# Transposes inside the attention slots moved from TensorE to DMA, with other references, bank plan and orders, in an eight-core attention and feed-forward kernel

### Which function is being tuned?

```python
x = x + _layernorm(attn(_layernorm(x), ...))          # x: 8 x 2048 x 1024
x = x + _layernorm(ffn(_layernorm(x), ...))

# attn: 16 heads of 64
xn = layernorm(x) * ln_g + ln_b
w = sigmoid(xn @ Wx @ Ww + bw);  k = xn @ Wk;  v = xn @ Wv;  r = sigmoid(xn @ Wr)
def step(state, inp):                                 # over the 2048 positions
    state = (1.0 - wt)[..., None] * state + kt[..., None] * vt[..., None, :]
    out = einsum('bhd,bhde->bhe', rt, state)
y = outs @ Wo

# ffn: weights as int32 codes, dequantised per group of 128 rows
y = silu(layernorm(x) @ w1 + fc1_bias)                # 1024 -> 4096
z = y @ w2 + fc2_bias                                 # 4096 -> 1024
return x + 0.5 * z
```

### What does the change do?

The transposes of the normalised input for chunks 5 to 15 and of the scaled keys for all slots become DMA transposes from SBUF to SBUF, issued by SyncE; the scaling by gamma and beta then works in place. The keys are scaled against two references, in the middle of each half of the chunk, in place of four, so the constant matrix has 324 columns in place of 454 and VectorE does two multiplications per half of the heads in place of four. PSUM banks are given by a plan; the first decay block of a slot takes the bank of the state matmul. The residual sum (vector_u) stands behind the second pev; slots 0, 1 and 14 have their work in another order; GpSimd now casts all of Wo.

```diff
-KT_OFF = [0, 32, 96, 192]
-KT_SZ = [32, 64, 96, 128]
-R_C = 320
+K1_C = 64
+R_C = 192
...
-NE = 454
+NE = 324
...
-PRE = [("K", i) for i in range(8)] + [("Z", i) for i in range(2)] + [("R", i) for i in range(4)]
+PRE = [("K", i) for i in range(8)] + [("Z", i) for i in range(2)] + [("R", i) for i in range(2)]
...
     if s == 0:
-        blks = [("Z", 2), ("Z", 3), ("V", 0), ("V", 1), ("R", 6), ("R", 7)]
-    else:
-        blks = [("V", 2 * s), ("V", 2 * s + 1)]
+        return [[("R", 3)], [("R", 4)], [("R", 5)], [("V", 0), ("V", 1)], [("Z", 2)], [("Z", 3)],
+                [], []]
+    blks = [("V", 2 * s), ("V", 2 * s + 1)]
...
+    if s == 1:
+        blks += [("R", 6), ("R", 7)]
...
+BANK = {blk: n % 4 for n, blk in enumerate(PRE + LEAD[0] + [b for pt in FILL[0] for b in pt])}
+for _s in range(1, NCH):
+    BANK.update(zip(LEAD[_s], (0, 1)))
+    BANK.update(zip([b for pt in FILL[_s] for b in pt],
+                    (2, 3, 4, 2, 3, 2, 3, 2) if _s < NCH - 1 else (2, 3, 2, 3, 0, 1)))
...
-DQ_N = [0] + [3] * 11 + [4] * 3 + [3]
+DQ_N = [0, 2] + [3] * 9 + [4] * 4 + [3]
...
         for s in range(NCH):
+            for c in XT[s]:
+                if s:
+                    xn_transpose(e, c)
...
                 fx_load(e, 0)
...
+            if 0 < s < NCH - 1:
+                k_transpose(e, s)
             for t in DQ[s][:1]:
                 dq_store(e, t)
...
+            if s == 14:
+                w1_load(e, 1)
...
+    def xn_transpose(e, c):
+        p, t0 = c // 2, 128 * (c % 2)
+        e.wait_ge(s_xn, c + 1)
+        if p >= 3:
+            e.wait_ge(s_mm["V"], 4 * (p - 2))
+        e.dma_start_transpose(out=xn_fm[p % 3][:, :, t0:t0 + 128],
+                              in_=xn_tm[:, :]).then_inc(d_xt, 16)
+
+    def k_transpose(e, c):
+        e.wait_ge(s_kt, 4 * (c + 1))
+        if c:
+            e.wait_ge(s_sa, c)
+        e.dma_start_transpose(out=khtm[:, :].rearrange("q (k f) -> q k f", k=KSL),
+                              in_=kt3[:, :, :].rearrange("q k t -> q (k t)")).then_inc(d_kh, 16)
...
         for i in range(NSUB):
-            sr = KT_SZ[i]
+            sr = W * (i + 1)
+            kh = ktil if i < 2 else kt3
...
-    def tensor_kT(e, c):
-
-        if XT[c]:
-            e.wait_ge(s_xnf, XT[c][0] + 1)
-        elif c:
-            e.wait_ge(s_S, c)
-        for k in range(KSL):
-            ins = e.transpose(tbb[:, 128 * k:128 * (k + 1)], ktil[:, k, 192:320], idn[:, :])
-        ins.then_inc(s_tk, 1)
-
     def tensor_sadd(e, c):
-        e.wait_ge(s_kh, c + 1)
+        e.wait_ge(d_kh, 16 * (c + 1))
+        if c:
+            e.wait_ge(s_S, c)
+            e.wait_ge(s_sp, 2 * c + 3)
+        else:
+            e.wait_ge(s_xnf, 5)
...
-        for i in range(NSUB):
-            e.tensor_mul(out=ktil[:, a:b, KT_OFF[i]:KT_OFF[i] + KT_SZ[i]],
-                         in0=kfm[p % 2][:, a:b, t0:t0 + KT_SZ[i]],
-                         in1=Ec[:, a:b, KT_OFF[i]:KT_OFF[i] + KT_SZ[i]]).then_inc(s_kt, 1)
+        for h, kh in enumerate((ktil, kt3)):
+            n = 64 * (h + 1)
+            e.tensor_mul(out=kh[:, a:b, :], in0=kfm[p % 2][:, a:b, t0:t0 + n],
+                         in1=Ec[:, a:b, K1_C * h:K1_C * h + n]).then_inc(s_kt, 1)
...
         vector_kt(e, s, 0)
+        if s > 1:
+            dequant()
+        vector_kt(e, s, 1)
+        fill(2)
+        vector_pe(e, s, 0)
+        if s:
+            fill(3)
+        for c in XT[s]:
+            vector_xnf(e, c)
+        fill(4)
+        vector_pe(e, s, 1)
+        fill(5)
         if s:
             vector_u(e, s - 1)
...
-            e.tensor_copy(out=khtm[:, :], in_=tbb[:, :]).then_inc(s_kh, 1)
-        dequant(3)
+        dequant(4 if s < 13 else 2)
         if s + 1 < NCH:
             vector_state(e, s)
+        dequant(4)
```

More of the change, by code:

```diff
@@ L24 @@
 NCH = T // L
-KT_OFF = [0, 32, 96, 192]
-KT_SZ = [32, 64, 96, 128]
-R_C = 320
-DEL_C = 448
-EPS_C = 449
-ES_C = 450
-NE = 454
-EST = 456
+K1_C = 64
+R_C = 192
+DEL_C = 320
+EPS_C = 321
+ES_C = 322
+NE = 324
+EST = 324
 def build_constants():
     ind = np.triu(np.ones((L, L), np.float32))
-    zero = np.zeros(L, np.float32)
     U = np.zeros((L, NE), np.float32)
-    for i in range(NSUB):
[L42 to L45, removed]
+    for h in range(2):
+        ref = ind[:, 64 * h + 31]
+        for s in range(64 * (h + 1)):
+            U[:, K1_C * h + s] = ind[:, s] - ref
+        for t in range(64 * h, 64 * (h + 1)):
             U[:, R_C + t] = ref - ind[:, t]
-        U[:, ES_C + i] = -ref
+        U[:, ES_C + h] = -ref
     U[:, DEL_C] = -ind[:, 127]
@@ L75 @@
     FILL[NCH - 1][3 + _i] = [("F", _i)]
-LEAD = [[("O", 2 * s - 2), ("O", 2 * s - 1)] if s else [("R", 4), ("R", 5)] for s in range(NCH)]
+LEAD = [[("O", 2 * s - 2), ("O", 2 * s - 1)] if s else [("R", 2)] for s in range(NCH)]
 ORDER = list(PRE)
@@ L81 @@
 ORDER += [("O", 2 * NCH - 2), ("O", 2 * NCH - 1)]
-BLK_N = {blk: n for n, blk in enumerate(ORDER)}
+BANK = {blk: n % 4 for n, blk in enumerate(PRE + LEAD[0] + [b for pt in FILL[0] for b in pt])}
[3 more added lines that the diff above has]
+                    (2, 3, 4, 2, 3, 2, 3, 2) if _s < NCH - 1 else (2, 3, 2, 3, 0, 1)))
+BANK.update({("O", 2 * NCH - 2): 2, ("O", 2 * NCH - 1): 3})
+PREV, _last = {}, {}
+for _b in ORDER:
+    if BANK[_b] < 4:
+        PREV[_b] = _last.get(BANK[_b])
+    _last[BANK[_b]] = _b
 NPB = 4
+NW0 = 27
 NDQ = 48
@@ L160, in build @@
         Eb.append(sb(f"Eb{i}", [128, KSL, EST], BF16))
-    ktil = sb("ktil", [128, KSL, 320], BF16)
+    ktil = sb("ktil", [128, KSL, 64], BF16)
+    kt3 = sb("kt3", [128, KSL, 128], BF16)
     rtil = sb("rtil", [128, KSL, 128], BF16)
@@ L166, in build @@
     xn_fm = [None] * 3
+    at[0] = max(at[0], hbase + 28672)
     xn_fm[1] = sb("xn_fm1", [128, KSL, 256], BF16)
@@ L236, in build @@
     mbanks = [up[:, 0:512], up[:, 512:1024], op, tb] + pb
+    pb.append(tb)
     f1b = [up[:, 0:512], up[:, 512:1024], op]
@@ L246, in build @@
     s_init, s_bw = sem("s_init"), sem("s_bw")
-    s_ck, s_cw, s_cp, s_co = sem("s_ck"), sem("s_cw"), sem("s_cp"), sem("s_co")
+    s_ck, s_cw, s_cp = sem("s_ck"), sem("s_cw"), sem("s_cp")
     s_Mmm, s_Mev = sem("s_Mmm"), sem("s_Mev")
@@ L261, in build @@
     s_P, s_pe, s_PV, s_y = sem("s_P"), sem("s_pe"), sem("s_PV"), sem("s_y")
-    s_tk, s_kh, s_sa, s_Sa, s_Sd, s_S = (sem("s_tk"), sem("s_kh"), sem("s_sa"), sem("s_Sa"),
-                                         sem("s_Sd"), sem("s_S"))
+    s_sa, s_Sa, s_Sd, s_S = sem("s_sa"), sem("s_Sa"), sem("s_Sd"), sem("s_S")
+    d_xt, d_kh = sem("d_xt"), sem("d_kh")
     d_xr = [sem(f"d_xr{i}") for i in range(3)]
@@ L360, in sync_prog @@
             wb_load(n)
+        k_transpose(e, 0)
+        e.wait_ge(s_cp, 28)
+        xr_load(e, 0)
         e.wait_ge(d_scl, 32)
@@ L366, in sync_prog @@
         for s in range(NCH):
-            if s + 6 < NCH:
-                x_load(s + 6)
[L369 to L378, removed]
+            for c in XT[s]:
+                if s:
+                    xn_transpose(e, c)
+            if s == 0:
+                e.wait_ge(s_cp, 32)
+                dq_load(e, 0)
+            else:
+                xr_load(e, s)
+            if s == 1:
+                dq_load(e, 1)
+                dq_load(e, 2)
+                x_load(6)
+            if s and s + 6 < NCH:
+                x_load(s + 6)
             if s == 13:
@@ L397, in sync_prog, with xr_load @@
                 dq_store(e, t)
+            if s == 14:
+                w1_load(e, 1)
         sync_ffn(e)
+    def xr_load(e, s):
+        if s >= 3:
+            e.wait_ge(d_u[s % 3], 16 * (s // 3))
+        e.dma_start(out=xr[s % 3][:, :],
+                    in_=x[L * s:L * (s + 1), :]).then_inc(d_xr[s % 3], 16)
+    def xn_transpose(e, c):
[11 more added lines that the diff above has]
+                              in_=kt3[:, :, :].rearrange("q k t -> q (k t)")).then_inc(d_kh, 16)
     def attn_stores(e, c):
@@ L443, in sync_ffn @@
         w1_load(e, 3)
-        attn_stores(e, NCH - 2)
         for m in range(NQ2):
@@ L448, in sync_ffn @@
         e.wait_ge(s_r, 32)
-        e.wait_ge(s_tx, 16)
-        e.wait_ge(s_kt, 8 * NCH)
+        e.wait_ge(d_xt, 16 * (NCH - 5))
+        e.wait_ge(s_kt, 4 * NCH)
         e.wait_ge(s_rt, 2 * NCH)
@@ L459, in sync_ffn @@
             q2_load(e, m)
+        attn_stores(e, NCH - 2)
         attn_stores(e, NCH - 1)
@@ L509, in tensor_prog @@
                 tensor_xT(e, 2)
-        tensor_xT(e, 3)
+            if k == 5:
+                tensor_xT(e, 3)
         for blk in PRE[4:8]:
@@ L548, in tensor_xT @@
         e.wait_ge(s_xn, c + 1)
+        if c == 4:
+            e.wait_ge(s_Mev, 16)
         if c >= 2:
-            e.wait_ge(s_xnf, c - 1 if c < 4 else c)
-        if c >= 5:
-            e.wait_ge(s_S, c - 4)
+            e.wait_ge(s_xnf, c - 1)
         for k in range(KSL):
@@ L559, in tensor_block @@
         kd, idx = blk
[L560 to L563, removed]
+        bank = pb[BANK[blk]]
+        if blk not in PREV:
```

(92 more changed lines are left out.)

3 lines of the change are left out of this document (removed).

### What did one profiled run look like?

How to read it: one execution, slowest core, us unless ns; L and a number is a source line. 1 busy time by engine, 2 the same in 40 slices (tenths; PEclk the granted TensorE clock), 3 DMA queues, 4 the chain that set the end, 5 groups by cost and what they waited for, 6 DMA issues and landing times.

```text
span 929.5 us, 18083 instructions; the slowest of 8 cores (922.5 to 929.5 us)
## 1 busy us (share of the span) xinstructions
PE 875.4 (94%) x6152; PEld 461.7 (50%) x6152; DVE 431.0 (46%) x850; ACT 374.8 (40%) x604; POOL 260.3 (28%) x303
## 2 busy tenths in 40 slices
PE   3898889999999999999779999999999999999996
PEld 2545546666656566555334444444444444444442
DVE  5212788888888888776554443200421004200123
ACT  3338445756666565757433401233013421043111
POOL 3335233333333333222120035400242004320041
PEclk9999989999999999999789999999999999999998
DMA  8999846655555555488979962230123101310021
GB/s 253 328 304 306 223 142 182 182 153 176 169 176 172 172 131 145 157 268 273 227 244 299 319 163 91 70 66 1 45 85 76 24 1 48 90 46 0 2 68 45
DMA packets 56709, 137.58 MB, mean 148 GB/s; under 512 B 21002, under 2 KB 21258, under 8 KB 55468
## 3 DMA queue, kind: packets, MB, share of 16 engines
q1 hardware_dynamic: 56556, 136.29, 49.4%
q0 software_dynamic: 64, 0.13, 0.1%
HBM read 98.78 MB, written 33.69 MB: 143 GB/s over the span
## 4 chain that ended last, share of the span: by engine, by line
PE 77%; DVE 6%; issue 5%; ACT 4%; DMA 3%; SPq 2%; POOL 1%; DVEq 0%; ACTq 0%; POOLq 0%
PE pb L756 24%; PE up L724 15%; PE op L724 8%; PE pb L604 8%; PE pb L589 6%; PE pb L575 5%; DMA wsa<-Wk 2%; SPq L424 2%; PE up L618 2%; PE pb L521 1%; PE up L633 1%; DMA w_d<-dqw 1%; DVE xr L899 1%; DVE bn L904 1%; PE op L658 1%
## 5 line engine op out<-in xcount | busy, mean ns | idle before, releaser
L756 PE MATMUL pb<-fw,fh 128*128 128x512 bf16 x1024 | 221.7, 379 | 0.0
L756 PEld LDWEIGHTS pb<-fw,fh 128*128 128x128 bf16 x1024 | 100.2, 98 | 120.8
L724 PE MATMUL up<-fxn,fw 128*128 128x512 bf16 x664 | 150.3, 379 | 0.0
L1007 DVE SCALAR_TENSOR_TENSOR ft<-pb,ft 128x512 f32<-128x512 f32 x32 | 22.1, 691 | 235.0 <-PE pb L756 230.9
L724 PEld LDWEIGHTS up<-fxn,fw 128*128 128x128 bf16 x664 | 65.0, 98 | 78.3
L1162 ACT ACTIVATE fh<-up,colt 128x512 bf16<-128x512 f32 x83 | 57.0, 687 | 101.9 <-PE up L724 101.9
L1178 ACT ACTIVATE fo<-ft,rs 128x1024 f32<-128x1024 f32 (+1 forms) x17 | 20.1, 1187 | 181.5 <-POOL rs L1289 181.5
L1104 ACT ACTIVATE Eb<-up 128x454 bf16<-128x454 f32 x128 | 62.9, 546 | 40.1 <-PE up L618 40.0
L724 PE MATMUL op<-fxn,fw 128*128 128x512 bf16 x328 | 77.5, 379 | 0.0
L1279 POOL TENSOR_SCALAR rs<-mv 128x1 f32<-128x1 f32 x16 | 3.6, 227 | 238.7 <-DVE mv L1017 238.6
L589 PE MATMUL pb<-wM,xn_fm 128*128 128x512 bf16 x256 | 61.9, 385 | 1.2 <-ACT wM L1040 1.2
(11 more groups left out here) (109 smaller groups left out, 1152.4 us busy)
## 6 DMA issues: line engine op xcount, KB each, us to landing
dqi<-q SPq DMA_DIRECT2D x58, 512.0 KB, 6.0
w_d<-dqw SPq DMA_DIRECT2D x48, 256.0 KB, 2.9
xr<-x SPq DMA_DIRECT2D x16, 512.0 KB, 5.6
u_d<-xr SPq DMA_DIRECT2D x16, 512.0 KB, 6.5
fw<-w_d SPq DMA_DIRECT2D x4, 2048.0 KB, 13.0
fu<-u_d SPq DMA_DIRECT2D x16, 512.0 KB, 5.5
out<-fo SPq DMA_DIRECT2D x15, 512.0 KB, 3.8
xb<-x SPq DMA_DIRECT2D x14, 512.0 KB, 4.7
```

What stands on the lines that cost most here:

```text
L724: ins = e.matmul(bank, fw1[:, c0:c0 + 128], fx[:, 512 * k:512 * (k + 1)], start=(k == 0), stop=(k == KSL - 1), skip_group_check=True)
L756: ins = e.matmul(pb[i % 4], fh[:, 512 * k + 128 * j:512 * k + 128 * (j + 1)], fw2[:, D * k + 512 * hf:D * k + 512 * (hf + 1)], start=(k == ...
L1007: e.scalar_tensor_tensor(out=tl, in0=pb[i % 4], scalar=0.5, op0=ALU.mult, in1=tl, op1=ALU.add).then_inc(s_t, 1)
```

### What were the times without the change?

| what | value |
|---|---|
| profiled execution | 931.02 us, span of the slowest core 929.5 us |
| TensorE matmuls busy | 875.4 us (94% of the span) |
| VectorE / ScalarE / GpSimd busy | 431.0 / 374.8 / 260.3 us |
| 90 to 120 us | TensorE busy 27.66, clock 0.89, DMA share 0.84 |
| 120 to 150 us | TensorE busy 25.73, clock 0.89, DMA share 0.43 |
| 240 to 270 us | TensorE busy 30.00, VectorE 25.41, clock 1.00, DMA share 0.52 |
| 390 to 420 us | TensorE busy 29.63, VectorE 22.43, clock 1.00, DMA share 0.77 |
| 420 to 450 us | TensorE busy 25.63, clock 0.92, DMA share 0.93 |
| 450 to 480 us | TensorE busy 21.25, clock 0.80, DMA share 0.79 |
| state matmuls (15 groups of 16) | first at 107.6, last at 451.7 us |
| waits of TensorE in the slots | for yfm 7.4, for pev 5.8, for khtm 3.5, for Eb 2.3 us |
| the longest wait of the first F block | 6.9 us, for the residual sum (xr) |

### What happened to the run time?

The kernel now needs 2.4% less time.

The changed kernel takes 907.71 us against 930.16 us, a ratio of 0.9756 (95% interval 0.9723 to 0.9789); on a second chip it took 903.60 us against 931.45 us, 0.9703 (0.9677 to 0.9729). The profiled execution took 907.5 us, the span of its slowest core is 906.0 us.

The account below looks back on a forecast made before the run. TensorE was taken to bound the sixteen attention slots, so work leaving it there shortens the whole time. From 929.8 us, 27 us saved and 8 us lost gave 911 us, range 897 to 931.

Parts of the forecast that it names:

- 27 gained and 8 lost: Attention slots: 27 us saved on TensorE; 6 us lost in slot 14 and 2 us by later residual sums.
- The columns: Attention slots: exponent matmul shrinks from 454 to 324 columns, 0.054 us less each, times 128 is 7 us.
- The transposes: Attention slots: 15 sets of keys' transposes leave TensorE, 9.3 us, and 11 sets of the input's, 6.8 us.
- Waits that go: Attention slots: some 4 us saved from hand-over gaps and from the 3.5 us wait for the keys' copy.
- What the orders are worth: Attention slots: the sum has no term for a gain from new orders.
- Ten microseconds for the keys' transpose: Before the next state matmul: about 10 us for the keys' DMA transpose, estimated to land in 2 to 5 us.
- The rival: Each slot: transpose lands as late as 13 us, state matmul waits 3 us, about 948 us; chance of slower 0.20.
- Six microseconds lost in slot 14 and two by late residual sums: Slot 14: keys' transpose queues behind the feed-forward input's 16 us transpose, 6 us lost; later residual sums, 2 us.

### Why was the prediction right, and where its sum was not?

The forecast was 911 us in a range of 897 to 931; it came to 907.71 us, and to 903.60 us on a second chip. The main cause is the one forecast: TensorE is the limit in the attention slots, and its slot became 1.68 us shorter, from 24.68 to 23.00 us (the mean of ten steady slots). Of this 0.44 us are fewer columns, 0.87 us transposes that left TensorE, and 0.37 us waits that went: they were 3.9 us in ten slots before and at most 1.1 us on any core after. The state matmul of the fifteenth slot starts 27.8 us earlier (medians over the cores, 451.6 and 423.8 us), and behind it some 3 us are lost. The forecast had 27 gained and 8 lost.

- **The columns, put at 7 us.** Right in its own time: four pairs of exponent matmuls a slot, each 0.11 us shorter in step (0.38 to 0.27 us), are 7.0 us over 16 slots, or 55 ns a matmul. The Trainium skill, in "TensorE: Matmul & The Clock Gate", section "Back-to-back issue gap", gives N/2.4 + 2.5 ns for an isolated matmul at full clock; an estimate from it for 130 columns is 54 ns, and the trace agrees. With this part alone the kernel took 921.69 against 930.48 us, 8.8 less. The rest is mostly a wait of 3.5 us in ten slots for the outputs' copy (yfm), of which 0.5 us was left: VectorE scales a half of keys and receptances 0.40 us faster for two references, so the residual sum behind it starts that much sooner, GpSimd's statistics take 0.32 us less, and ScalarE's normalised copy, behind which the outputs' copy stands, starts 0.73 us sooner.
- **The transposes, put at 9.3 + 6.8 us.** Too much: the length of a set of eight (0.62 us) was taken for its price. The step to the next group is 0.46 us, so 26 sets are 12 us. And with the references and the DMA transposes alone the slot fell by only 0.58 us more, to 23.39, and the time to 919.06 us: the wait for the outputs' copy came back (3.4 us in ten slots), and one block early on waited 6.7 us on the slowest core for the residual sum to free its bank.
- **Waits that go, put at some 4 us of gaps and of the wait for the keys' copy.** That wait did not go: it was 3.5 us before, and after it is 4.6 us on the slowest core (median 5.8), now for the DMA. What went was the longest wait before, 7.4 us for the outputs' copy, which the forecast did not count.
- **What the orders are worth, put at nothing.** This is the step that failed. References and transposes alone took 919.06 us; plan and orders took off the other 11 us. Of these 6.8 us are won before the third state matmul (148.1 against 154.9 us, medians over the cores), and no run isolates what wins them, the orders of the first slots or the bank plan. Another 3.9 us are won in the ten slots, from 23.39 to 23.00 us each. With the copy of the normalised residual (1.24 us on ScalarE) back between the two decay blocks and the outputs' copy behind the receptance block, the slot took 23.65 us and the kernel 910.93 us, against 903.60 us unchanged on the same chip; the copy delays a decay block, that delays VectorE, and TensorE waits 0.56 us in nearly each slot for VectorE's masked copy of the score products (pev). With the outputs' copy alone put back, the slot stayed at 22.98 us; with the residual sum put back, at 23.05. So the place of that one ScalarE instruction, alone or together with the outputs' copy, keeps the gain from turning into a wait; by itself it was not put back.
- **Ten microseconds for the keys' transpose, which would land in 2 to 5 us.** It landed in 3.2 to 10.4 us on the slowest core, median 6.1, and in ten steady slots TensorE never waited for it. The rival, landing as late as 13 us with 3 us of waiting in each slot and 948 us in all, came true in the second slot alone: there it landed in 10.4 to 13.4 us on the eight cores, and TensorE waited 2.0 to 5.1 us. With plain copies in place of all transposes the steady slot took 22.99 us, so they lie off the path there.
- **Six microseconds lost in slot 14 and two by late residual sums.** They did not come: at the fifteenth slot's state matmul TensorE waited 2.2 us for the keys on the slowest core and 2.7 at most, and the two slots up to it were 3.1 us shorter. The feed-forward input's transpose ahead of it took 10.3 us to issue there, not 15.9. A smaller loss came elsewhere and was not foreseen: the second feed-forward matmul waits for the last dequantised codes, 5.2 us on the slowest core, and the stretch from its start to the end grew from 395.9 to 402.7 us there, and by 1.6 us on the median core. The DMA engines are busy for 0.91 of the time from 450 to 480 us and for 0.99 of it from 480 to 510, and the codes end only 24 us earlier than before, while TensorE is there 30 us earlier. With 3 MB fewer to reload there, the codes came 13 us earlier and that stretch took 395.7 or 395.8 us in all eight cores. Before the change the last block of codes started at 538.2 us and TensorE had begun the same matmul at 533.6: just in time, which the forecast did not look at.

So the mechanism was right, and that the 27 us came out as 27.8 was luck: the transposes were priced 4 us too high, and the waits that the shorter scaling and the orders took away were left out. The time came out 3 us below the forecast because the loss behind the slots was smaller than the 8 us put there; it also lay in another place.

### What carries over to other kernels?

Price an instruction on a pipelined engine by the step to the next one, not by its length. When work leaves the engine that bounds a stage, the others' order has to move with it: 0.87 us a slot taken off TensorE brought 0.58 us, and 0.39 us more came only with the new plan and orders, in which an instruction of 1.24 us on ScalarE stands where it is idle. Follow a wait back through every engine to its start: what brought ScalarE's copy forward when only the references changed were shorter multiplications on VectorE and quicker statistics on GpSimd, not its own shorter exponentials. And look at the stream that ends just in time beside the path (here the codes of the second weight): it is the next bound, and takes back what the stage ahead of it gains beyond its slack.

### What did the runs show of the hardware?

- A DMA transpose of 256 KB from SBUF to SBUF takes SyncE 1.24 us to issue, a plain copy of the same 0.48 us (keys) or 0.61 us (input). With copies the busy time of the 16 DMA engines over the run was 457 us, with transposes 492 us and on the second chip 480 (medians over the cores): 24 to 36 us for 26 transfers, or 0.9 to 1.4 us of all 16 engines each. The Trainium skill, in "Advanced Engine Details and Errata", section "X-Bar Transpose (TRN2)", says that transpose DMAs are as fast as regular ones. That does not hold for the engines' time here. To landing, the medians over all cores are 5.0 us for the keys' transposes and 4.2 for copies of them, and 3.1 and 3.2 us for the input's.
- VectorE's multiplication with gamma and beta in place in SBUF took 311 ns, the one from PSUM 335 ns: moving the source out of PSUM saved hardly anything.
- The slot period of the changed kernel lies between 22.98 and 23.11 us on all 16 cores of two chips (medians 23.00 and 23.05), while its whole time differs by 0.5% between them: 0.39 us a slot can be read from one trace where the whole times, chip against chip, can't tell it.
